# 138 unread row-tiled matmuls ahead of the first max unit of a fused decoder layer

## The chip, the cores and the metric

One Trainium2 chip (trn2), all 8 cores of it. Each core runs the same program on 8 of the 64 batch rows. The metric is the device time in microseconds (us) of the slowest core.

## The reference

A post-norm decoder layer over x of 64 x 256 x 256 (batch, tokens, features), all in float32:

```python
x = _layernorm(x + _L0_attn_ref(x, Wq, bq, Wk, bk, Wv, bv, Wp, bp))   # 16 heads of 16, causal softmax
x = _layernorm(x + _L0_xattn_ref(x, ctx_1024))                        # one head, 77 keys, causal mask, no projections
x = _layernorm(x + _L0_ffn_ref(x, weight))                            # x @ (ternary(weight) * scale).T
```

with

```python
attn = einsum('bhsd,bhtd->bhst', q, k) / sqrt(16);  attn = softmax(where(causal, attn, -inf))
y = einsum('bhst,bhtd->bhsd', attn, v) ... @ Wp.T + bp
scores = einsum('bqd,bkd->bqk', query, value) - 1e9 * (not causal);  result = softmax(scores) @ value
scale = max(mean(abs(weight)), 1e-5);  w_ternary = clip(round(weight / scale), -1, 1)
```

## The kernel before, in words

A core works through its 8 batch rows n in a software pipeline. Every engine runs a list of steps that is written out by hand (`ORDER`), each step being a small function that waits on semaphores and issues its instructions; the engines meet only in those semaphores. Engines execute their streams in order.

The steps of one batch row that matter here:

- `xT_hi`, `xT_lo` (ScalarE and POOL or DVE, L491, L271) split x transposed into a rounded part in fp32r and the rest; the weights are split in the same way into `wT_hi` and `wT_lo` (L482, L599), from `w_raw`.
- `qk` (TensorE, L798 to L816; the matmuls stand in the helper `three_passes`, L761) makes Q and K of half the heads (c is 0 or 1) with three fp32r passes over two feature blocks into `ps_head`: 12 matmuls of 256 columns. Batch row 0 has some matmuls on a zero tile `idle` ahead of it (`stay_warm`, L775). `v` does the same for the values.
- `qk_hi`, `rest`, `qk_mid`, `low` split Q and K into three bf16 parts (ScalarE L501, DVE L634, ScalarE L508, POOL or DVE L285).
- `stack` (SP, L340 to L355; the DMAs are issued in the helper `put`, L279) copies these parts by DMA into stacked tiles `q_stack` and `k_stack`: 96 rows hold six products of parts, 30 more rows hold the causal mask (`load_masks`, L328), and two rows hold the row maxima. There are three such pairs of tiles, for three batch rows under way. For batch row 0, `first_stack` does it in two halves on SP, and `stack_k` puts five of the parts of each half through POOL's queue.
- `max_unit` (TensorE, L833 to L851) multiplies stacked Q with stacked K for the row maxima: 12 units a batch row, four bf16 matmuls each (L849), into two banks `ps_max` in turn. Its first unit for a batch row waits for the masks and for the stacks (`need_stack`, L223); DVE reads each bank (`maxr`, L648), and a unit waits until the one two before it has been read.
- `negmax` (POOL, L423 and L426) negates the maxima of six units, `mT` (TensorE, L861) transposes them, `mT_copy` (ScalarE, L525) copies them, and `mrow` (SP, L361) puts them by DMA into the two rows of `q_stack`.
- `st` (TensorE, L878) multiplies the stacks once more, now with maxima, into the banks `ps_st`; `exp` (ScalarE, L533), `sel` (POOL, L411) and `av` (`attend`, TensorE, L903) follow. `attend` gives each of four heads 32 columns of the array (`tile_position`).
- `proj`, the norms, the cross attention (`h1T`, `score` L943, `pT`, `xav` L960) and the ternary layer (`ffn` L980) close a batch row.

The orders around the change, as the lists have them:

```python
"tensor": "qk*2 bias_row v qk max*6 mT qk max*2 abs_sum max*2 v st max*2 st*3 mT st*2 qk av max*2 av ..."
"sync":   "load_xT*3 load_rest load_masks first_stack load_masks load_x first_stack load_x*2 load_xT mrow stack "
          "load_ctx mrow load_xT load_masks stack mrow*2 ..."
"scalar": "xT_hi w_hi*4 qk_hi qk_mid qk_hi qk_mid xT_hi v_copy qk_hi mT_copy xT_hi qk_mid qk_hi qk_mid v_copy exp*6 ..."
```

So TensorE does qk of batch row 0 (both halves), the row of the output bias (`bias_row`, L794 and L795, plain f32), v of row 0, the first half of qk of row 1, and then the first six max units; SP issues, after the stacks of row 0, two loads of x (L316), one of xT (L305), the first `mrow` (L361), and then the whole stack of row 1. The tiles of the change are `w_raw` (f32), `wT_hi[0]` (fp32r), `idle` (bf16, zeros) and the banks `ps_max` and `ps_st`.

Of the kernel before, what the change touches and what calls it, by code (L numbers as in the profile page):

```python
# [26 lines left out]
P = 128  # L27
# [92 lines left out]
def decoder_layer(nc, x, xT, ctx_in, ctxT_in, weights, vectors, bp, out):  # L120
    B, S, E = x.shape
# [11 lines left out]
    with ExitStack() as ctx:  # L133
        def sb(name, shape, dt=F32):
            return ctx.enter_context(nc.sbuf_tensor(name, shape, dt))

        def bank(name):
            return ctx.enter_context(nc.psum_tensor(name, [P, 512], F32))
# [6 lines left out]
        ps_tail, ps_max, ps_st = ([bank(f"{n}{i}") for i in range(2)] for n in ("ps_tail", "ps_max", "ps_st"))  # L145
# [11 lines left out]
        idle = sb("idle", [P, 512], BF16)  # L157
        w_raw = sb("w_raw", [P, 5, EC, E])
        wT_hi = [sb(f"wT_hi{i}", [P, EC, E], F32R) for i in range(4)]
# [63 lines left out]
        def need_stack(eng, n, c):  # L223
            b, turn = n % SBUF, n // SBUF
            if n == 0:
                eng.wait_ge(q_in[b][c], (PRODUCTS + (c == 0)) * D)
                eng.wait_ge(k_in[b][c], D)
                eng.wait_ge(k_early[c], (PRODUCTS - 1) * D)
            else:
                first = PRODUCTS if b == 0 else PRODUCTS + 1  # L230
                eng.wait_ge(q_in[b][1], (first + turn * (PRODUCTS + 1)) * D)
                eng.wait_ge(k_in[b][1], ((1 if b == 0 else PRODUCTS) + turn * PRODUCTS) * D)
# [523 lines left out]
        def _(pe):  # L756
# [73 lines left out]

            def max_unit(n, k):  # L833
                unit, c, qq, u = UNITS * n + k, k // 6, k % 6 // 3, k % 3
                if k == 0 and n < SBUF:
                    pe.wait_ge(mask_in[n], 2 * D)
                if k % 6 == 0:
                    need_stack(pe, n, c)
                if unit - 1 > 0:
                    pe.wait_ge(max_ok, unit - 1)  # L840
                qs, ks = stack[n % SBUF]
                first, second = slice(0, P), slice(P, S)
                for j in range(4):
                    if u == 0:
                        r, queries, keys, depth = 4 * qq + j, first, first, P
                    else:
                        r, queries, keys, depth = (4 * qq + 2 * u - 2 + j // 2, second,
                                                   *((first, KROWS), (second, P))[j % 2])
                    last = pe.matmul(ps_max[k % 2][:, P * j:P * j + P], qs[0:depth, r, c, queries],  # L849
                                     ks[0:depth, r, c, keys], start=True, stop=True)  # L850
                last.then_inc(mm_max, 1)  # L851
# [121 lines left out]
            def ffn(n, k):  # L973
                stay_warm_last(n, WARM_LAST["ffn"])
                pe.wait_ge(h2T_lo_ok, n + 1)
                for t in range(T):
                    tok = slice(t * P, (t + 1) * P)
                    passes = [(part, c) for c in range(EC) for part in (h2T_hi, h2T_lo)]
                    for at, (part, c) in enumerate(passes):
                        last = pe.matmul(ps_tail[n % 2][:, t * E:(t + 1) * E], part[:, n % 2, c, tok], wfT[:, c, :],  # L980
                                         start=(at == 0), stop=(at == len(passes) - 1))
                last.then_inc(mm_ffn, 1)

            run("tensor", dict(qk=qk, v=v, max=max_unit, mT=mT, st=st, av=attend, proj=proj, h1T=h1_T, score=score, pT=p_T,
                               xav=xav, h2T=h2_T, ffn=ffn, abs_sum=abs_sum, bias_row=bias_row))

# [45 lines left out]
```

## Time and profile before

| | us |
|---|---|
| median of 2 runs | 250.03 (249.15 to 250.9) |
| profiled execution: span of the slowest core (core 2) | 248.4 |
| spans of the eight cores | 246.6 to 248.4 |
| TensorE busy with matmuls (PE) | 193.8 (78%) |
| TensorE busy with weight loads (PEld) | 150.7 (61%) |
| DVE, ScalarE (ACT), POOL busy | 165.7, 126.8, 142.0 |

The profiled execution is known by its span alone, from the first instruction to the last; the time of a run counts some 1.6 us more around it (median less span). PE stands for TensorE's matmuls, PEld for its weight loads, DVE for VectorE, ACT for ScalarE, POOL for GpSimd, SP for SyncE; SPq is the time in which SP issues DMAs. An f32 matmul appears as two instructions, each with a weight load; fp32r, bf16 and transposes as one. The end of a matmul is modelled, so what counts is the distance from start to start: of a merged row of several matmuls, its length less one duration, by the number of distances. A clock of 1.00 is the full granted clock of TensorE (2.4 GHz), 0.50 its lower level (1.2 GHz). Times of rows are from the start of the span.

### The profile page before, as it was taken

How to read it: one execution, taken by the hardware profiler on the slowest of the kernel's cores; microseconds unless marked ns; L12 is line 12 of the kernel's file. 1: busy time of each engine (PE TensorE's matmuls, PEld its weight loads, DVE VectorE, ACT ScalarE, POOL GpSimd, SP SyncE). 2: the span in 40 equal slices, each digit the busy share in tenths (PEclk: the TensorE clock that was granted, in tenths of full speed). 3: DMA queues.
4: the chain of work that ended last, by engine and by line, in shares of the span. 5: the costliest groups of instructions: out<-in, count | busy, mean ns of one | idle time of the engine just before them, and what ended most of it. 6: DMA issues, size and time to landing. Idle time of an engine off the chain costs nothing.

```text
span 248.4 us, 5278 instructions; the slowest of 8 cores (246.6 to 248.4 us)
## 1 busy us (share of the span) xinstructions
PE 193.8 (78%) x1836; PEld 150.7 (61%) x1840; DVE 165.7 (67%) x423; ACT 126.8 (51%) x285; POOL 142.0 (57%) x277
## 2 busy tenths in 40 slices
PE   7478668387659939997997997799769989779580
PEld 2266455265457738875975885678557767466270
DVE  4432754149446824886796998289749999887844
ACT  4332235138047625756785873187427788555410
POOL 7446093208917834664884698339527969841402
PEclk9756997979979985999999999589979999999857
DMA  6785869969926990896399299119941102110012
GB/s 151 216 161 110 154 190 117 130 114 121 123 30 137 116 106 7 104 119 76 70 128 193 54 126 122 17 46 131 118 97 53 44 4 67 30 42 1 26 61 84
DMA packets 26473, 23.58 MB, mean 95 GB/s; under 512 B 3238, under 2 KB 24623, under 8 KB 26447
## 3 DMA queue, kind: packets, MB, share of 16 engines
q1 hardware_dynamic: 26127, 22.59, 59.3%
q0 software_dynamic: 320, 0.66, 1.1%
q8 instruction: 15, 0.25, 0.5%
q14 instruction: 11, 0.09, 0.2%
HBM read 6.77 MB, written 2.10 MB: 36 GB/s over the span
## 4 chain that ended last, share of the span: by engine, by line
PE 32%; DMA 25%; SPq 19%; ACT 7%; DVE 7%; issue 6%; POOL 3%; DVEq 0%; POOLq 0%; ACTq 0%
SPq L279 16%; DMA q_stack<-parts 13%; DMA k_stack<-parts 6%; PE ps_head L761 6%; PE ps_st L878 5%; PE ps_max L849 5%; PE ps_av L903 3%; PE ps_tail L943 2%; PE ps_tail L980 2%; PE ps_tail L768 2%; DMA q_stack<-negmax_t 2%; DMA w_raw<-in_weights 2%; PE ps_tail L761 2%; POOL rstd L465 2%; ACT h L548 2%
## 5 line engine op out<-in xcount | busy, mean ns | idle before, releaser
L648 DVE TENSOR_REDUCE rowmax<-ps_max 128x2 f32<-128x512 f32 (+1 forms) x96 | 61.7, 678 | 42.7 <-PE ps_max L849 42.5
L411 POOL TENSOR_SCALAR_AFFINE_SELECT probs<-probs 128x256 f32<-128x256 f32 (+1 forms) x96 | 46.5, 498 | 45.9 <-ACT probs L533 44.9
L533 ACT ACTIVATE probs<-ps_st 128x512 f32<-128x512 f32 x96 | 54.1, 594 | 23.3 <-PE ps_st L878 23.2
L849 PE MATMUL ps_max<-k_stack,q_stack 128*128 128x128 bf16 (+1 forms) x384 | 36.6, 233 | 26.9 <-DMA q_stack<-parts 12.9
L849 PEld LDWEIGHTS ps_max<-k_stack,q_stack 128*128 128x128 bf16 (+1 forms) x384 | 26.4, 104 | 34.2 <-DMA q_stack<-parts 14.2
L878 PE MATMUL ps_st<-q_stack,k_stack 98*128 98x256 bf16 (+1 forms) x256 | 35.7, 264 | 2.8 <-DMA q_stack<-negmax_t 1.7
L465 POOL TENSOR_TENSOR rstd<-vareps,neg_half 128x2 f32<-128x2 f32 x24 | 17.2, 718 | 24.4 <-DVE negmean L717 24.4
L501 ACT ACTIVATE parts<-ps_head,vecs 128x256 bf16<-128x256 f32 x32 | 13.4, 468 | 32.9 <-DMA k_stack<-parts 20.2
L761 PE MATMUL ps_head<-xT_hi,wT_hi 128*128 128x256 f32 x64 | 21.8, 340 | 7.5 <-DVE rest L634 2.8
L903 PE MATMUL ps_av<-probs,v_ext 128*32 128x128 f32 (+1 forms) x512 | 26.6, 337 | 0.0
L878 PEld LDWEIGHTS ps_st<-q_stack,k_stack 98*128 98x128 bf16 x256 | 19.8, 105 | 9.6 <-ACT probs L533 3.4
L634 DVE SCALAR_TENSOR_TENSOR rest<-ps_head,vecs,parts 128x256 f32<-128x256 f32 x32 | 13.9, 477 | 16.2 <-ACT parts L501 16.2
L548 ACT ACTIVATE h<-h,shift,rstd 128x256 f32<-128x256 f32 x32 | 17.4, 592 | 6.7 <-POOL shift L468 6.6
L761 PEld LDWEIGHTS ps_head<-xT_hi,wT_hi 128*128 128x128 f32 x64 | 14.3, 223 | 10.7 <-issue 10.6
L761 PE MATMUL ps_head<-xT_lo,wT_hi 128*128 128x256 f32 x64 | 20.1, 313 | 0.0
L761 PE MATMUL ps_head<-xT_hi,wT_lo 128*128 128x256 f32 x64 | 19.9, 310 | 0.0
L903 PEld LDWEIGHTS ps_av<-probs,v_ext 128*32 128x32 f32 x512 | 14.0, 111 | 9.4 <-issue 1.9
L285 POOL TENSOR_TENSOR parts<-rest,parts 128x512 bf16<-128x512 f32 x14 | 16.1, 1162 | 0.4 <-ACT parts L508 0.3
L761 PEld LDWEIGHTS ps_head<-xT_lo,wT_hi 128*128 128x128 f32 x64 | 14.3, 224 | 0.0
L761 PEld LDWEIGHTS ps_head<-xT_hi,wT_lo 128*128 128x128 f32 x64 | 14.2, 222 | 0.0
L658 DVE STREAM_TRANSPOSE y_raw<-ps_av 128x512 f32<-128x512 f32 x16 | 11.4, 711 | 4.3 <-PE ps_av L903 4.1
L768 PE MATMUL ps_tail<-ident,h 128*128 128x128 f32 x64 | 10.7, 297 | 3.9 <-ACT h L548 3.5
(103 smaller groups left out, 416.9 us busy)
## 6 DMA issues: line engine op xcount, KB each, us to landing
q_stack<-parts SPq DMA_DIRECT2D x42, 128.0 KB
k_stack<-parts SPq DMA_DIRECT2D x42, 128.0 KB, 6.6
xT_raw<-in_xT SPq DMA_DIRECT2D x8, 256.0 KB, 4.8
xt<-in_x SPq DMA_DIRECT2D x8, 256.0 KB, 5.5
out<-o_sb SPq DMA_DIRECT2D x8, 256.0 KB, 2.2
w_raw<-in_weights SPq DMA_DIRECT2D x5, 256.0 KB, 4.8
k_stack<-mask_wide SPq DMA_DIRECT2D x3, 256.0 KB, 7.1
q_stack<-parts SPq DMA_DIRECT2D x12, 64.0 KB
```

Source lines behind the costliest of these rows:

```text
L279: eng.dma_start(stack[n % SBUF][i][DH * at:DH * at + DH, :, chunks, :], parts[:, part, i, chunks, :])\
L285: eng.tensor_tensor(out=parts[:, 2, :, c, :], in0=rest[:, c], in1=parts[:, 1, :, c, :], op=ALU.subtract)\
L411: pool.affine_select(out=part, in_=part, compare_op=ALU.is_ge, fill=0.0, base=0, pattern=[[0, heads], [1, P]], channel_multiplier=-1).then ...
L465: pool.tensor_tensor(out=rstd[:, b, ln], in0=vareps[:, b, ln], in1=neg_half[:, :], op=ALU.pow).then_inc(rstd_ok[ln], 1)
L533: act.activation(probs[:, g % 2, k % 6, :], ps_st[k % 2][:, :], ACT.Exp, scale=SCALE).then_inc(exp_ok, 1)
L548: last = act.activation(z[:, t, :], z[:, t, :], ACT.Identity, bias=shift[:, n % 2, ln, t:t + 1], scale=rstd[:, n % 2, ln, t:t + 1])
L648: dve.tensor_reduce(dst, ps_max[k % 2][:, :].rearrange("p (j c) -> p j c", c=cols), axis=AX.X, op=ALU.max, negate=True).then_inc(max_ok, 1)
L761: last = pe.matmul(dst, a, m, start=(at == 0), stop=(at == len(passes) - 1))
L768: last = pe.transpose(ps_tail[n % 2][:, (c * T + t) * P:(c * T + t + 1) * P], src[:, n % 2, t, c * P:(c + 1) * P], ident[:, :])
L849: last = pe.matmul(ps_max[k % 2][:, P * j:P * j + P], qs[0:depth, r, c, queries], ks[0:depth, r, c, keys], start=True, stop=True)
L878: last = pe.matmul(ps_st[k % 2][:, at:at + queries.stop - queries.start], ks[0:KROWS + 2, 4 * qq + j, c, keys], qs[0:KROWS + 2, 4 * qq + j ...
L903: last = pe.matmul(ps_av[HW * j:HW * j + HW, qq * S + kb * P:qq * S + S], v_ext[:, n % 2, kb, R * c + 4 * qq + j, :], pr, start=(kb == 0), ...
```

## The change

A function `warm_rows` is added, and TensorE calls it once, at the head of the first max unit (batch row 0, unit 0), before that unit's waits. It issues 138 matmuls whose results nobody reads, into banks that later matmuls start afresh. In each set the operands go round the groups of rows (32 or 64 partitions at a time), and the banks go round with them; a matmul over fewer than 128 rows uses that group of rows of the array.

```diff
+            def row_tiled(banks, rows, times, left, right, width):
+                for i in range(times):
+                    at = rows * (i % (P // rows))
+                    pe.matmul(banks[i % len(banks)][:, 0:width], left[at:at + rows], right[at:at + rows],
+                              start=True, stop=True)
+
+
+            def warm_rows():
+                four = [ps_max[0], ps_max[1], ps_st[0], ps_st[1]]
+                f, fr = w_raw[:, 0].rearrange("p c e -> p (c e)"), wT_hi[0][:, :, :].rearrange("p c e -> p (c e)")
+                bf = idle
+                row_tiled(four, 32, 24, f[:, 0:P], f[:, 0:S], S)
+                row_tiled(four, 32, 24, f[:, 0:P], f[:, 0:P], P)
+                row_tiled(four, 32, 24, fr[:, 0:P], fr[:, 0:S], S)
+                row_tiled(four, 32, 24, bf[:, 0:P], bf[:, 0:S], S)
+                row_tiled(four, 32, 24, bf[:, 0:P], bf[:, 0:P], P)
+                row_tiled(four[:2], 64, 12, f[:, 0:P], f[:, 0:S], S)
+                row_tiled(four[:1], 128, 6, f[:, 0:P], f[:, 0:S], S)
+
+
             def max_unit(n, k):
                 unit, c, qq, u = UNITS * n + k, k // 6, k % 6 // 3, k % 3
+                if unit == 0:
+                    warm_rows()
                 if k == 0 and n < SBUF:
                     pe.wait_ge(mask_in[n], 2 * D)
                 if k % 6 == 0:
                     need_stack(pe, n, c)
```

S is 256 and P is 128. The sets in order: 24 matmuls in f32 over 32 rows with 256 moving columns, 24 in f32 with 128, 24 in fp32r with 256, 24 in bf16 with 256, 24 in bf16 with 128 (bf16 on the zeros of `idle`), 12 in f32 over 64 rows with 256, and 6 in f32 over all 128 rows with 256. The stationary operand has 128 columns in all of them.

## Rows read from the trace of the kernel before

**Rows 1.** Cores: us from first to last instruction, mean granted TensorE clock.

```profile
core 2: 248.4 us, clock 0.897
```

**Rows 2.** The page's part 4: shares of the chain that ended last, by engine.

```profile
PE 32%; DMA 25%; SPq 19%; ACT 7%; DVE 7%; issue 6%; POOL 3%; DVEq 0%; POOLq 0%; ACTq 0%
```

**Rows 3.** That chain in order of time, core 2: start, length (us), what.

```profile
31.76 0.47 SPq L305
...
32.27 0.70 SPq L361
...
34.39 0.60 SPq L279
...
41.53 8.19 DMA k_stack<-parts
...
49.97 0.71 PE ps_max L849 x8
```

**Rows 4.** Timeline of TensorE, core 2: start, us, line; idle before in brackets.

```profile
25.24 0.28 PE L761 MATMUL ps_head<-xT_hi,wT_lo 128*128 128x256 f32 x1
25.36 0.63 PE L849 MATMUL ps_max<-k_stack,q_stack 128*128 128x128 bf16 x8
...
30.12 0.23 PE L861 MATMUL ps_av<-ident_b,negmax 128*32 128x128 bf16 x1 [0.73 <-POOL negmax L426]
...
49.97 0.71 PE L849 MATMUL ps_max<-k_stack,q_stack 128*128 128x128 bf16 x8 [4.51 <-DMA k_stack<-parts]
```

**Rows 5.** Timeline of ScalarE, core 2.

```profile
30.39 0.27 ACT L525 ACTIVATE negmax_t<-ps_av 32x128 bf16<-32x128 bf16 x1 [3.99 <-PE ps_av L861]
...
32.50 0.84 ACT L501 ACTIVATE parts<-ps_head,vecs 128x256 bf16<-128x256 f32 x2 [0.80 <-DMA k_stack<-parts]
```

**Rows 6.** Timeline of TensorE, core 3.

```profile
20.67 0.63 PE L849 MATMUL ps_max<-k_stack,q_stack 128*128 128x128 bf16 x8
...
25.43 0.23 PE L861 MATMUL ps_av<-ident_b,negmax 128*32 128x128 bf16 x1 [0.73 <-POOL negmax L426]
```

**Rows 7.** Windows, core 2: five engines busy (x), PEclk, DMA share, GB/s.

```profile
15.00:20.00 5.00, 5.00 (x17) 3.25 (x16) 2.29 (x5) 1.99 (x4) 1.12 (x3) 0.50 0.63 113
...
25.00:30.00 5.00, 3.20 (x31) 1.90 (x30) 4.20 (x8) 0.84 (x2) 0.36 (x2) 1.00 1.05 180
30.00:35.00 5.00, 2.78 (x25) 2.41 (x26) 1.89 (x5) 2.77 (x6) 3.81 (x5) 1.00 0.62 178
```

**Rows 8.** Timeline of TensorE, core 2, at five places.

```profile
16.50 1.91 PE L794 MATMUL ps_tail<-w_raw,bv_bc 128*128 128x256 f32 x4
...
24.05 0.28 PE L761 MATMUL ps_head<-xT_lo,wT_hi 128*128 128x256 f32 x1
24.17 0.28 PE L761 MATMUL ps_head<-xT_hi,wT_lo 128*128 128x256 f32 x1
...
120.26 0.86 PE L903 MATMUL ps_av<-probs,v_ext 128*32 128x256 f32 x16
121.05 0.35 PE L849 MATMUL ps_max<-k_stack,q_stack 96*128 96x128 bf16 x3
...
222.51 1.12 PE L943 MATMUL ps_tail<-ctxT,h1T 128*128 128x77 f32 x8 [0.74 <-ACT h1T L556]
```

**Rows 9.** Lines by form, TensorE's matmuls: busy us, mean ns, idle before.

```profile
L849 PE MATMUL ps_max<-k_stack,q_stack 128*128 128x128 bf16 x256 | 33.5, 232 | 22.4 <-DMA q_stack<-parts 12.9 <-DMA k_stack<-parts 8.4 <-DVE rowmax L648 0.6
...
L943 PE MATMUL ps_tail<-ctxT,h1T 128*128 128x77 f32 x64 | 8.7, 279 | 0.8 <-ACT h1T L556 0.7
...
L794 PE MATMUL ps_tail<-w_raw,bv_bc 128*128 128x256 f32 x4 | 1.9, 632 | 0.0
```

**Rows 10.** Timeline of SP's issuing, core 2.

```profile
30.61 1.10 SPq L316 DMA_DIRECT2D xt<-in_x  x2
31.76 0.47 SPq L305 DMA_DIRECT2D xT_raw<-in_xT  x1
```

**Rows 11.** Timeline of TensorE's weight loads, core 2.

```profile
24.05 0.19 PEld L761 LDWEIGHTS ps_head<-xT_hi,wT_lo 128*128 128x128 f32 x1
24.18 0.19 PEld L761 LDWEIGHTS ps_head<-xT_hi,wT_hi 128*128 128x128 f32 x1
```

## The prediction

> **What bounds the kernel now.** I read first the spans of the cores [rows 1]: the eight lie within 1.8 us of each other, and the profiled one (core 2) is the slowest, 248.4 us. The shown times are 249.15 and 250.9, median 250.03, so some 1.6 us lie around the span; I work with differences in the span and add them to the median. A measurement here tells about 2% (5 us) from no change. Second the shares of the chain that ended last [rows 2]: TensorE has only a third of it, transfers a quarter, SP's issuing (SPq) a fifth. No engine is the bound over the whole span, so the stage has to be read by itself.
>
> That stage runs from 25 to 50 us. In the chain in order of time [rows 3] it is SP that carries it: one issue after the other, through the x and xT loads, the row maxima of batch row 0 (L361, at 32.27) and the stacks of batch row 1, the last issued at 41.53; that one lands 8.19 us later, and only then does TensorE start the maxima of batch row 1, at 49.97, after 4.51 us of idle time [rows 3, 4]. TensorE's work of 25 to 45 us hangs on that SP chain at one point: SP's L361 waits for the row maxima, which need the first six max units, the negate on POOL, the transpose mT on TensorE (30.12) and its copy on ScalarE (30.39, 0.27 long) [rows 4, 5].
>
> **Where the added block stands.** It comes ahead of max unit 0, in TensorE's own stream, which is in order. The reader should look at what stands ahead of that unit now: the last pass of the second batch row's qk starts at 25.24, the first max at 25.36, with no idle time named between them [rows 4]. On core 3, the earliest, it is the same at 20.67 [rows 6], and the other six show no idle time there either. So the wait on Q and K is already met when TensorE comes to it: there is no hole to fill, and every microsecond of the block delays all that follows on TensorE. The block itself waits for nothing: its operands were read by passes before it.
>
> **What the block costs.** An f32 matmul is two instructions in this trace (two calls of L794 give x4). So: A 24 f32 matmuls over 32 rows and 256 columns, 48 instructions; B the same over 128 columns, 48; C 24 fp32r, 256 columns; D 24 bf16, 256; E 24 bf16, 128; F 12 f32 over 64 rows, 48/2 = 24 instructions; G 6 f32 over 128 rows, 12.
>
> Pace of one instruction if they go one after the other at 2.4 GHz:
> - f32, 256 columns: L794 ran at granted clock 0.50 [rows 7], (1.91 - 0.63)/3 = 0.427 us from start to start [rows 8, 9], so 0.213 at full clock.
> - f32, up to 128 columns: L943 streams only 77 columns, yet takes (1.12 - 0.28)/7 = 0.120 [rows 8, 9]. Two passes over 77 columns would be 0.064 at the rate above, so there the weight load sets the pace. 128 columns stream for 0.107, so 0.120 for B too.
> - fp32r, 256: 24.05 to 24.17, 0.12 [rows 8]. bf16, 128: (0.63 - 0.23)/7 = 0.057 [rows 4, 9]; 256 columns twice that, 0.114.
>
> In series: A 48 x 0.213 = 10.2, B 48 x 0.120 = 5.8, C 24 x 0.12 = 2.9, D 24 x 0.114 = 2.7, E 24 x 0.057 = 1.4, F 24 x 0.213 = 5.1, G 12 x 0.213 = 2.6: 30.7 us. That is the upper end.
>
> But A to E go round four groups of 32 rows, each into a bank of its own, and F round two of 64. No row of this kernel has several row groups in flight (L795 has one). The nearest is attend (L903), four groups of 32 columns side by side: 16 f32 instructions, half with 256 and half with 128 columns, from 120.26 until the next starts at 121.05, 0.79 us [rows 8]. In series that is 8 x 0.213 + 8 x 0.107 = 2.56, so it gains 3.24 of a possible 4. With 3.24 for A to E and half of it for F: 10.2, 5.8, 2.9, 2.7 and 1.4 give 23.0/3.24 = 7.1, F 5.1/1.62 = 3.1, G 2.6: 12.8 us. The full four and two would give 5.8 + 2.6 + 2.6 = 11.0, the lower end. Against the short ones speaks that attend's 49 ns (0.79/16) is the quickest pace of a load with its matmul that the trace has; held to that, B becomes 2.4 instead of 1.8 and C, D and E 1.2 each instead of 0.9, 0.8 and 0.4: 2.1 us more. I take 14.0, between the two. The Trainium skill ("TensorE: Matmul & The Clock Gate", Measured speedup vs the span model) gives 3.07 for four row groups of 32; by it the sum would be 7.5 + 3.1 + 2.6, some 13 us, as an estimate, and no run here shows it yet.
>
> **What of it is on the path.** On core 2, with the block X long, mT's copy ends at 30.66 + X; SP issued L361 at 32.27, so 1.6 us of X are covered by SP's own issuing. The next stop is the high part of batch row 1's second half, which SP puts at 34.39; on ScalarE it starts at 32.50 and takes 0.84 [rows 3, 5]. Left where it is against the rest, it would allow 34.39 - 33.34 = 1.05 us; but what it waited for is the transfer of k_stack (0.80), which with X to spare is long down. I take 1.4 us, between 1.05 and 1.6. What is late next is everything SP issues from L361 on: the stacks of batch row 1, and by them all later batch rows; nothing in the chain after 50 us is slack that could take it up. While SP waits, the two x loads and the xT load (three of 256 KB, issued from 30.61 on) [rows 3, 10] come down alone. Now, at 178 GB/s [rows 7], they would take 4.4 us, until about 36, and so lie beside the first stack transfers from 34.39. That returns between 0 and 1.7 us of the 8.19; I take 0.5, since the chain is bound by issuing until 41.53. The block's own instruction fetch and the changes of tile shape I cost at nothing, they are a few among 204 instructions; up to 1 us if a change of shape empties the array each time.
>
> Shift: 14.0 - 1.4 - 0.5 = 12.1. Time: 250.0 + 12.1 = 262 us. With the block between 11.0 and 16, 258 to 264. Cores that start earlier have more cover, as core 3 with mT at 25.43 [rows 6]; the late one sets the end.
>
> **Rivals** (time = 248.1 + X, with the same 1.9 taken off).
> 1. Within a row group the weight load is not hidden behind the matmul before it. Then each instruction costs load and stream, four groups side by side: A 12 x (0.213 + 0.120) = 4.0, B 12 x 0.227 = 2.7, C 6 x 0.227 = 1.4, D and E 6 x 0.171 and 6 x 0.114 = 1.7 (a bf16 load at the whole 0.057), F and G 4.0 each: 17.8 us, 266 us. Against it: on the whole array fp32r goes at 0.12 per matmul, with loads starting at the same pace (0.19 long, 24.05 to 24.18) [rows 11] while the matmul of 24.05 (0.28) is under way on the same rows [rows 8]; load and stream in series would be some 0.23. In the Trainium skill (the same page, Part 3, The mechanism) a weight load overlaps running matmuls only when the row group differs; this trace differs from that on the full array, and of groups of 32 rows it shows nothing.
> 2. The loads of all row groups go one behind the other: every f32 or fp32r instruction at least 0.120, every bf16 one 0.057: (48 + 48 + 24) x 0.120 + 48 x 0.057 + F 24 x 0.120 + G 2.6 = 22.6 us, 271 us. For it: L943 shows that a load of 128 f32 columns takes its 0.12 when no matmul is long enough to cover it; L903's loads are of 32 columns and say nothing on 128.
> 3. No two row groups run at once: 30.7 us, 279 us. Against it: attend's 3.24.
> 4. The clock. Core 2 ran at 0.50, the 1.2 GHz level, through 15 to 20 us although TensorE was busy for all 5.00 us [rows 7]; at half clock all through, the block is about 27 us, 275 us; over a part of the block, as much less. Against it: at 25 the clock is at 1.00 and the block leaves TensorE no pause.
> 5. Not slower: the block keeps the clock at 2.4 GHz through what follows. TensorE has 32% of the chain, 79 us, at a mean clock of 0.897 [rows 1, 2]; that is 0.206 of the time at the lower level, 16 us of the chain, of which at most half, 8 us, can come back. With the 11 us of the lower end it is 250.0 + 11.0 - 1.9 - 8 = 251 us. It decides only if the clock never falls again, and it falls in pauses such as the 4.51 us ahead of 49.97, which the block doesn't remove. That the change does nothing (matmuls not issued, or hidden behind the wait) needs an idle stretch ahead of 25.36, and there is none.
>
> **Chances.** Forecast, block of 11 to 16 us: 0.52. Rival 1: 0.14. Rival 2: 0.15. Rival 3: 0.07. Rival 4 for most of the block: 0.06. Rival 5, or hidden: 0.06. The range of 8 in 10 goes from 256.5 (3 us of cover more than I count) to 274, past rivals 1 and 2; it leaves out rival 3, part of 4, and 5. Slower by over 2% (above 255) is 0.94, within 2% 0.05, faster 0.01.
>
> **What would show it.** Right: in the profile of after, some 204 instructions of the new line in one stretch of 13 to 15 us from about 25 (21 to 25 by core), A near 3 us, G near 2.6, no idle time ahead of the first; SP at L361 waiting some 12 us for mT's copy; the first max of batch row 1 near 62. The pace of A to E names the rival: an f32 instruction of A each 0.07 us for the forecast, 0.08 for rival 1 (and G at 0.33 each), 0.12 in both A and B for rival 2, 0.21 in A for rival 3. Granted clock 0.5 in the block is rival 4. Wrong altogether: L361 as early as before, or the later stages drawing together by more than 2 us.

## The result and the profile after

The changed kernel took 263.25 us (262.84 to 263.67), before 250.03: ratio 1.0506, 95% interval 1.0451 to 1.0562, or 11.3 to 14.0 us. The forecast was 262 us. The profiled execution's slowest core is core 7, with a span of 261.1 us against 248.4 [rows 1]. The time agrees with the forecast, but two terms of its sum were off in opposite ways, as the rows show, so part of the agreement is luck. The sets are called A to G as in the prediction.

The block first: the timeline of TensorE on core 7, the whole of it cut to the first instructions of each set.

```profile
24.14 0.28 PE L761 MATMUL ps_head<-xT_hi,wT_lo 128*128 128x256 f32 x1
24.36 0.48 PE L836 MATMUL ps_max<-w_raw 32*128 32x256 f32 x2
...
24.89 0.38 PE L836 MATMUL ps_max<-w_raw 32*128 32x256 f32 x2
24.90 0.38 PE L836 MATMUL ps_st<-w_raw 32*128 32x256 f32 x2
25.11 0.38 PE L836 MATMUL ps_max<-w_raw 32*128 32x256 f32 x2
...
27.05 0.27 PE L836 MATMUL ps_max<-w_raw 32*128 32x128 f32 x2
...
27.16 0.28 PE L836 MATMUL ps_max<-w_raw 32*128 32x128 f32 x2
...
28.30 0.36 PE L836 MATMUL ps_max<-wT_hi 32*128 32x256 f32 x2
...
29.10 0.29 PE L836 MATMUL ps_max<-idle 32*128 32x256 bf16 x2
...
29.76 0.23 PE L836 MATMUL ps_max<-idle 32*128 32x128 bf16 x2
...
29.89 0.23 PE L836 MATMUL ps_max<-idle 32*128 32x128 bf16 x2
...
29.95 0.22 PE L836 MATMUL ps_max<-idle 32*128 32x128 bf16 x2
...
30.26 5.65 PE L836 MATMUL ps_max<-w_raw 64*128 64x256 f32 x36
35.74 0.62 PE L871 MATMUL ps_max<-k_stack,q_stack 128*128 128x128 bf16 x8
...
40.50 0.23 PE L883 MATMUL ps_av<-ident_b,negmax 128*32 128x128 bf16 x1 [0.73 <-POOL negmax L426]
...
59.49 1.01 PE L871 MATMUL ps_max<-k_stack,q_stack 128*128 128x128 bf16 x8 [4.12 <-DMA k_stack<-parts]
```

No idle time stands ahead of the block or of the max unit behind it, as [rows 4] had none. The block lasts from 24.36 to 35.74, 11.4 us, on this core. By set, from start to start: A 2.69, B 1.25, C 0.80, D 0.66, E 0.50, F and G together 5.48. Four f32 instructions of A begin every 0.215 us (24.89 to 25.11), the pace that the prediction took for one instruction over all rows (0.213): the four row groups run fully side by side. Four of B begin every 0.11 us, though each loads 128 f32 columns, so the loads of the groups run side by side too; and E's 24 instructions take 21 ns each with the change to F counted in, four in some 0.06 us (29.89 to 29.95) within the set, far under attend's 49 ns.

The block isn't equally long on every core: 11.3 to 13.0 us, 12.0 on average. On core 6 TensorE pauses inside set E, and the profile names no wait for it, only "issue":

```profile
31.23 0.23 PE L836 MATMUL ps_st<-idle 32*128 32x128 bf16 x2 [1.48 <-issue]
```

The same instruction has such a pause on core 0 (0.32 us), and on one to four cores in three other runs with the whole block. The prediction put the block's own instruction fetch at nothing; whether this is the fetch, no run shows.

The clock and TensorE's share in the same stretch, in windows (busy time of the five engines, granted clock, DMA share, GB/s). The first two lines are core 7, with full clock throughout; the third is core 2.

```profile
25.00:30.00 5.00, 5.00 (x154) 4.87 (x150) 0.00 (x0) 0.30 (x1) 0.00 (x0) 1.00 0.93 152
30.00:35.00 5.00, 5.00 (x54) 4.13 (x44) 0.00 (x0) 0.00 (x0) 0.00 (x0) 1.00 0.58 172
...
30.00:35.00 5.00, 5.00 (x31) 3.97 (x28) 0.00 (x0) 0.00 (x0) 0.00 (x0) 0.81 0.66 148
```

In this profile four of the eight cores, 0 to 3 (one die of the chip), have a granted clock of 0.81 over long stretches, which no other profile here shows; on cores 2 and 3 it begins inside the block, and theirs last 12.9 and 12.8 us.

What it does to SP, in the timeline of SP's issuing on core 7:

```profile
30.42 0.46 SPq L305 DMA_DIRECT2D xT_raw<-in_xT  x1
41.06 1.42 SPq L361 DMA_DIRECT2D q_stack<-negmax_t  x2
42.52 0.61 SPq L347 DMA_DIRECT2D q_stack<-zero_rows  x1
...
47.16 2.47 SPq L279 DMA_DIRECT2D q_stack<-parts  x2
...
51.55 0.58 SPq L279 DMA_DIRECT2D k_stack<-parts  x1
```

SP stands idle from 30.88 to 41.06, where before it went from L305 to L361 without a pause [rows 3]. In the chain in order of time one of the two issues at 47.16 takes 1.84 us by itself. The stacks' last transfer, issued at 51.55, takes 7.70 us and releases the first max of batch row 1:

```profile
47.16 1.84 SPq L279
...
51.55 7.70 DMA k_stack<-parts
...
59.49 1.01 PE ps_max L871 x8
```

Over the eight cores that unit begins at 58.75 on average, 9.6 us later than before (49.13; core 2's 49.97 is in [rows 4]). From there to the end of the span it is 199.6 us on average against 198.3. On cores 4 to 7 alone the unit begins 10.2 us later, and the way to the end is 198.7 us against 198.3. So the stage of the block gave some 10 us, and the rest of the measured difference came later, on single cores: core 7 needs 261.1 - 59.49 = 201.6 us there, cores 4 to 6 197.5 to 197.9. The other execution of this measurement (263.67 us) has one such core too: core 4 with a span of 261.9 us, the other seven 255.1 to 257.7.

### The profile page after: what moved, and what is told of

It reads as the page before. It is cut to its first block, busy times and chain, and to the rows that moved or that the text cites. A ratio compares the mean times of both kernels' runs of the same rounds, so it can differ in the third digit from the quotient of the medians.

```text
span 261.1 us, 5690 instructions; the slowest of 8 cores (253.8 to 261.1 us)
## 1 busy us (share of the span) xinstructions
PE 207.9 (80%) x2044; PEld 164.2 (63%) x2044; DVE 166.0 (64%) x423; ACT 127.5 (49%) x285; POOL 142.1 (54%) x277
## 4 chain that ended last, share of the span: by engine, by line
PE 40%; DMA 23%; SPq 14%; ACT 7%; DVE 7%; issue 5%; POOL 3%; DVEq 0%; POOLq 0%; ACTq 0%
SPq L279 13%; DMA q_stack<-parts 13%; PE ps_head L761 8%; PE ps_st L900 6%; DMA k_stack<-parts 6%; PE ps_max L871 5%; PE ps_max L836 4%; PE ps_av L925 3%; PE ps_tail L768 2%; PE ps_tail L965 2%; PE ps_tail L1002 2%; DMA w_raw<-in_weights 2%; DVE rowmax L648 2%; PE ps_tail L761 2%; DMA q_stack<-negmax_t 2%
## 5 line engine op out<-in xcount | busy, mean ns | idle before, releaser
L533 ACT ACTIVATE probs<-ps_st 128x512 f32<-128x512 f32 x96 | 54.3, 595 | 23.4 <-PE ps_st L900 23.1
L871 PE MATMUL ps_max<-k_stack,q_stack 128*128 128x128 bf16 (+1 forms) x384 | 37.3, 235 | 26.1 <-DMA q_stack<-parts 10.1
L871 PEld LDWEIGHTS ps_max<-k_stack,q_stack 128*128 128x128 bf16 (+1 forms) x384 | 27.1, 105 | 33.1 <-issue 13.2
L501 ACT ACTIVATE parts<-ps_head,vecs 128x256 bf16<-128x256 f32 x32 | 13.5, 472 | 32.6 <-DMA k_stack<-parts 19.0
L761 PE MATMUL ps_head<-xT_hi,wT_hi 128*128 128x256 f32 x64 | 22.4, 350 | 7.2 <-DVE wT_lo L599 3.0
L925 PE MATMUL ps_av<-probs,v_ext 128*32 128x128 f32 (+1 forms) x512 | 26.6, 337 | 0.0
L761 PEld LDWEIGHTS ps_head<-xT_hi,wT_hi 128*128 128x128 f32 x64 | 15.0, 234 | 9.8 <-issue 9.6
L761 PE MATMUL ps_head<-xT_lo,wT_hi 128*128 128x256 f32 x64 | 20.7, 323 | 0.0
L761 PE MATMUL ps_head<-xT_hi,wT_lo 128*128 128x256 f32 x64 | 20.6, 322 | 0.0
L423 POOL TENSOR_TENSOR negmax<-rowmax,zeros 128x16 bf16<-128x16 f32 x16 | 3.5, 219 | 24.5 <-DVE rowmax L648 24.4
L761 PEld LDWEIGHTS ps_head<-xT_lo,wT_hi 128*128 128x128 f32 x64 | 14.9, 233 | 0.0
L761 PEld LDWEIGHTS ps_head<-xT_hi,wT_lo 128*128 128x128 f32 x64 | 14.9, 233 | 0.0
L525 ACT ACTIVATE negmax_t<-ps_av 32x128 bf16<-32x128 bf16 x16 | 4.1, 257 | 20.8 <-PE ps_av L883 20.7
```

The source lines that it names most:

```text
L533: act.activation(probs[:, g % 2, k % 6, :], ps_st[k % 2][:, :], ACT.Exp, scale=SCALE).then_inc(exp_ok, 1)
L761: last = pe.matmul(dst, a, m, start=(at == 0), stop=(at == len(passes) - 1))
L925: last = pe.matmul(ps_av[HW * j:HW * j + HW, qq * S + kb * P:qq * S + S], v_ext[:, n % 2, kb, R * c + 4 * qq + j, :], pr, start=(kb == 0), ...
```

## The experiments

Theory 1: the block delays the maxima of batch row 0, and by SP's L361 everything from batch row 1 on, by its length less what SP's own issuing covers (1.9 us); and, since the profile of before had eight equal cores and that of after had not, it also lets early differences between the cores through to the end. Each expectation names its rival. All times below are beside runs of the kernel before on the same chip (250.5 to 251.3 us).

**The change again.** No edit.

> The changed kernel once more, as the yardstick for the others on this chip. Its profile showed a block of 11.4 us and a first max of batch row 1 that was 9.5 us later, but an end 13 us later. Theory 1 (the block delays the stage by its length less 1.9 us, and with SP's cover used up the early differences between cores reach the end): ratio 1.04 to 1.055, spans of the eight cores 4 to 8 us apart, against 1.8 us before. Rival (a cost beyond the delay that each core pays alike): the same ratio, but spans within 2 us of each other.

261.34 us, ratio 1.0441 (1.0409 to 1.0472), 10.8 us more. The first max of batch row 1 begins at 59.32 on average, 10.2 us later; from there to the end it is 197.5 us. The ratio is as expected; the spread, 255.7 to 258.7, 3.0 us, is neither theory 1's 4 to 8 nor the rival's 2. The block is 11.3 to 11.7 us on seven cores and 12.8 on core 4, 1.20 of it the pause in set E, and the clock is 1.00 through it on all eight. The intervals of the two measurements share only 1.0451 to 1.0472, 11.3 to 11.8 us. The longer way from batch row 1 to the end, in the first profile, wasn't repeated, so nothing shows that it belongs to the block.

**Does the spread between cores belong to the block?** The kernel before, once more.

> The kernel before once more, for a second profile of its eight cores. Theory 1 as first put (SP's issuing evens out the early differences between the cores, and the block takes that away): the first maxima of batch row 0 start over a range of 4 to 5 us by core, those of batch row 1 within 2 us, and the eight spans lie within 2 to 3 us, as in the first profile. Rival (the spans differ by 5 us or more without any block, by what happens after batch row 1, and the first profile's 1.8 us was chance): spans 4 us or more apart with batch row 1 starting within 2 us.

Ratio 1.0008 (0.9977 to 1.0039). The cores view of its profile:

```profile
core 0: 244.1 us, clock 0.934
core 1: 239.1 us, clock 0.916
...
core 6: 248.8 us, clock 0.903
```

The spans lie 9.7 us apart without any block, 4.7 without core 1, and in 43 more executions of the kernel before they are never less than 2.7 us apart. The 1.8 us of the first profile were chance, and the half of theory 1 that spoke of the spread has fallen. Of the rival one part missed: the first maxima of batch row 1 start over 3.7 us (46.89 to 50.55) and not within 2. From there to the end it is 197.0 us on average, and only 192.1 on core 1.

**Only the length, or what is in it?** 53 plain bf16 matmuls on zeros.

```diff
-                row_tiled(four, 32, 24, f[:, 0:P], f[:, 0:S], S)
...
-                row_tiled(four[:1], 128, 6, f[:, 0:P], f[:, 0:S], S)
+                for i in range(53):
+                    pe.matmul(four[i % 4][:, :], bf[:, 0:P], bf[:, :], start=True, stop=True)
```

> In place of the block, 53 bf16 matmuls of 512 columns over all rows on the zero tile, 53 x 0.215 = 11.4 us: the same length with no row groups, no f32 and no data. Theory 1 (only the length counts): as the changed kernel within 1.5 us, 261 to 265 us. Rival (real data or the row groups take the clock down later, which would be the surplus of 3.7 us): 258 to 260 us, with a higher mean granted clock.

261.93 us, ratio 1.0471 (1.0424 to 1.0517), which can't be told from 1.0441. Row groups, types and data show no cost beyond their length; by the two intervals one of up to some 2 us could hide.

**Side by side or one after the other?** All five sets over 32 rows in the first group of rows.

```diff
-                    at = rows * (i % (P // rows))
+                    at = rows * (i % (P // rows)) if rows > 32 else 0
```

> The same 138 matmuls, but the five sets over 32 rows all use the first group of rows. If the four groups ran side by side because of their positions, these sets go one after the other now: 48 x 0.213 + 48 x 0.12 + 24 x 0.12 + 24 x 0.11 + 24 x 0.057 = 23 us in place of 5.9, so the block is 28 us and the time 278 to 282 us. Rival (matmuls into different banks overlap whatever their rows): unchanged, 262 to 264 us.

297.69 us, ratio 1.1875 (1.1833 to 1.1917): the rival falls, and the block (25.60 to 73.46 on core 2) is some 20 us longer than the 28 expected. Timeline of TensorE on core 2, then windows (columns as above):

```profile
25.60 1.13 PE L836 MATMUL ps_max<-w_raw 32*128 32x256 f32 x4
...
27.43 1.02 PE L836 MATMUL ps_max<-w_raw 32*128 32x256 f32 x4
28.30 1.02 PE L836 MATMUL ps_st<-w_raw 32*128 32x256 f32 x4
...
31.87 1.91 PE L836 MATMUL ps_max<-w_raw 32*128 32x256 f32 x4
33.58 1.91 PE L836 MATMUL ps_st<-w_raw 32*128 32x256 f32 x4
...
73.46 0.62 PE L871 MATMUL ps_max<-k_stack,q_stack 128*128 128x128 bf16 x8
```

```profile
25.00:30.00 5.00, 5.00 (x26) 4.28 (x25) 0.00 (x0) 0.84 (x2) 0.00 (x0) 0.99 0.93 165
30.00:35.00 5.00, 5.00 (x13) 3.82 (x13) 0.00 (x0) 0.00 (x0) 0.00 (x0) 0.50 0.59 173
...
65.00:70.00 5.00, 5.00 (x26) 3.94 (x26) 0.00 (x0) 0.00 (x0) 0.00 (x0) 0.50 0.00 0
70.00:75.00 5.00, 4.45 (x28) 3.08 (x26) 1.12 (x2) 0.00 (x0) 0.00 (x0) 0.92 0.00 0
```

Four instructions take 0.87 us at full clock, 0.217 each: one group alone goes at the serial pace, with the weight load hidden behind the matmul ahead of it. Then the clock falls to the 1.2 GHz level and the four take 1.71. The engine is busy for all of its time, and still the clock stays down until the sets over 64 and 128 rows are under way: F begins at 65.31 on core 2, and the clock is back between 70.5 and 71. What that hangs on, the next two runs try.

**Does a long f32 block over all rows lose the clock too?**

```diff
+                row_tiled(four, 128, 66, f[:, 0:P], f[:, 0:S], S)
```

in place of the seven sets.

> In place of the block, 66 f32 matmuls over all 128 rows, 132 instructions, 28.4 us at 2.4 GHz. With the five sets in one row group (297.7 us) the granted clock fell to 0.50 some 3 us into the block on every core and stayed there, though the engine was busy throughout. If that comes from using one group of rows alone, the clock here stays at 1.00 and the time is 250.5 + 28.4 - 0.6 = 277 to 280 us. Rival (a long dense f32 block takes the clock down on all cores whatever rows it uses): 0.50 again, a block of some 50 us, 295 to 302 us.

276.1 us, ratio 1.1021 (1.096 to 1.1082), 24.1 to 27.1 us for a block of 28.5, just under the range of 277 to 280. (With one group the fall came 4.3 us into the block on core 2, at 29.9, rather than 3.) The clock holds at 1.00 (windows of core 3):

```profile
25.00:30.00 5.00, 5.00 (x27) 4.43 (x26) 0.00 (x0) 0.84 (x2) 0.00 (x0) 1.00 1.06 164
...
45.00:50.00 5.00, 5.00 (x25) 4.41 (x24) 0.00 (x0) 0.00 (x0) 0.00 (x0) 1.00 0.00 0
```

**Two row groups.**

```diff
-                    at = rows * (i % (P // rows))
+                    at = rows * (i % (P // rows) % 2)
```

> The five sets over 32 rows go round two groups of rows in place of four. Side by side by group: half the pace of four, A 5.2, B 2.6, C 1.5, D 1.3 and E 0.8 us at clock 1.00, the block 16.9 us, the time 5.5 us above the changed kernel, 266 to 270 us. If the granted clock falls as it did with one group, the block is 25 to 28 us and the time 275 to 279 us. Rival (two groups share nothing): 23 us for the five sets, 280 us or more.

267.44 us, ratio 1.0677 (1.0606 to 1.0749). Two lines of A on core 7, and the windows:

```profile
26.03 0.60 PE L836 MATMUL ps_st<-w_raw 32*128 32x256 f32 x4
26.46 0.60 PE L836 MATMUL ps_max<-w_raw 32*128 32x256 f32 x4
```

```profile
25.00:30.00 5.00, 5.00 (x47) 4.38 (x47) 0.00 (x0) 0.84 (x2) 0.00 (x0) 1.00 1.08 172
30.00:35.00 5.00, 5.00 (x84) 4.87 (x82) 0.00 (x0) 0.00 (x0) 0.00 (x0) 1.00 0.67 149
```

Four instructions in 0.43 us, half the pace of four groups and double that of one; the block is 17.0 us (16.9 expected), and the clock stays at 1.00. In these runs only the block with matmuls confined to one group of 32 rows fell to 0.50. What in the chip ties the clock to the row groups is not shown.

**Less of it, and twice.** First only the first two sets.

```diff
                 row_tiled(four, 32, 24, f[:, 0:P], f[:, 0:S], S)
                 row_tiled(four, 32, 24, f[:, 0:P], f[:, 0:P], P)
-                row_tiled(four, 32, 24, fr[:, 0:P], fr[:, 0:S], S)
...
-                row_tiled(four[:1], 128, 6, f[:, 0:P], f[:, 0:S], S)
```

> Only the first two sets (96 f32 instructions over 32 rows, 3.9 us in the profile). Theory 1: first max of batch row 1 later by 3.9 - 1.9 = 2.0 us, end later by 2 to 4 us, 252 to 254 us. Rival (a fixed cost of some 3.7 us that comes with any block): 255.5 to 257 us.

253.55 us, ratio 1.0108 (1.0071 to 1.0145): no fixed cost. The block is 4.14 us long and delays the first max of batch row 1 by 1.8 us on average.

Then only the two bf16 sets.

```diff
-                row_tiled(four, 32, 24, f[:, 0:P], f[:, 0:S], S)
-                row_tiled(four, 32, 24, f[:, 0:P], f[:, 0:P], P)
-                row_tiled(four, 32, 24, fr[:, 0:P], fr[:, 0:S], S)
                 row_tiled(four, 32, 24, bf[:, 0:P], bf[:, 0:S], S)
                 row_tiled(four, 32, 24, bf[:, 0:P], bf[:, 0:P], P)
-                row_tiled(four[:2], 64, 12, f[:, 0:P], f[:, 0:S], S)
-                row_tiled(four[:1], 128, 6, f[:, 0:P], f[:, 0:S], S)
```

> Only the two bf16 sets (48 matmuls, 1.16 us in the profile). Theory 1 (SP's own issuing covers the first 1.4 us or so of any delay of the first maxima): no change, ratio 0.997 to 1.004, and SP's L361 starts right after the xT load (L305) on nearly every core. Rival (the block is paid microsecond for microsecond from the first): 251.7 us, ratio 1.0047 or more.

252.92 us, ratio 1.0069 (1.0037 to 1.0101), 0.9 to 2.5 us: theory 1 missed here, and the total is the rival's. SP did run on from L305 into L361 on all eight cores, the longest pause 0.12 us; on core 7, in its timeline:

```profile
31.02 0.46 SPq L305 DMA_DIRECT2D xT_raw<-in_xT  x1
31.53 1.44 SPq L361 DMA_DIRECT2D q_stack<-negmax_t  x2
33.01 0.61 SPq L347 DMA_DIRECT2D q_stack<-zero_rows  x1
34.80 0.60 SPq L279 DMA_DIRECT2D q_stack<-parts  x1
```

But the put at 34.80 waited 1.2 us for ScalarE's L501, which in the chain waits for a transfer of `k_stack` (29.26, 4.52 long); before, it followed L347 at once (33.73 + 0.61 to 34.39 in the same chain as [rows 3]). The first max of batch row 1 is 0.4 us later on average, for a block of 1.1. The same unit of the slowest core lay at 49.97 and at 50.55 in the two profiles of the kernel before and at 51.00 here, so the stage shows 0.4 to 1.0 of the 1.7 us. From there to the end it is 199.1 us on average against 198.3 and 197.0; nothing shows that this part belongs to the block.

And the block two times.

```diff
                 if unit == 0:
                     warm_rows()
+                    warm_rows()
```

> The whole block two times over, 22.8 us. Theory 1 (after the cover is used up, one for one): 11.4 us above the changed kernel, 272 to 274 us. Rival (each microsecond of block costs 1.16, as the 13.2 us of the first measurement over 11.4): 275.5 to 277 us.

273.66 us, ratio 1.0976 (1.0891 to 1.1061), 22.3 to 26.6 us for two blocks of 22.8 us in all, 22.8 to 24.2 by core: one for one; between theory 1 and the rival the interval does not decide, but with the 10.8 us of the single block the 1.16 has lost its ground.

**The same work where a hole is.** Ahead of the first max unit of batch row 1 (TensorE idles there for 4.51 us on core 2 [rows 4]), the first two sets, and then the whole block.

```diff
-                if unit == 0:
+                if unit == UNITS:
+                    pe.wait_ge(max_ok, UNITS)
+                    pe.wait_ge(exp_ok, 6)
                     warm_rows()
```

> The first two sets (3.9 us) moved ahead of the first max unit of batch row 1, where TensorE idles 4 to 4.5 us for the stacks; two waits that are long met keep them behind the reads of the banks. Theory 1 (a block costs only where no idle time covers it): the idle time ahead of that unit falls to under 1 us and the time stays, ratio 0.996 to 1.004, against the 1.0108 of the same sets ahead of the first unit of batch row 0. Rival (the matmuls cost wherever they stand, by the clock or by what follows): ratio 1.008 to 1.016.

251.66 us, ratio 1.0025 (0.9991 to 1.0058). On core 3 the block runs from 47.54 to the max unit, which starts with no idle time named:

```profile
51.47 0.28 PE L836 MATMUL ps_st<-w_raw 32*128 32x128 f32 x2
51.68 0.63 PE L868 MATMUL ps_max<-k_stack,q_stack 128*128 128x128 bf16 x8
```

> The whole block (11.4 us) ahead of the first max unit of batch row 1, behind the same two waits. Theory 1: the hole there covers its 4.1 to 4.5 us and the rest is paid, 7 us, 257 to 259.5 us, ratio 1.025 to 1.035. Rival (paid in full wherever it stands): 261 to 263 us.

257.23 us, ratio 1.0284 (1.0201 to 1.0368), 7.1 us as worked out: 11.4 less the hole. On four cores the pause in set E makes the block 12.2 to 12.8 us; on core 1, without one, it stands from 45.74 to 57.10 (its last two sets in one row here):

```profile
45.74 0.48 PE L836 MATMUL ps_max<-w_raw 32*128 32x256 f32 x2
...
51.61 5.65 PE L836 MATMUL ps_max<-w_raw 64*128 64x256 f32 x36
57.10 0.62 PE L873 MATMUL ps_max<-k_stack,q_stack 128*128 128x128 bf16 x8
```

The same instructions cost 10.8 us ahead of unit 0 and 7.1 us ahead of unit 12, the two sets 2.7 us and no change that can be told.

## Why the prediction came out as it did, step by step

- No hole ahead of the block: right. The wait on the stacks is met when TensorE comes to it, and the two runs with the block in a real hole show what the difference is worth.
- Its price is its length alone: right within the noise (plain zeros of the same length).
- The row groups run side by side: right; with one group 0.217 us an instruction, with two 0.108, with four 0.054.
- The length, 14.0 us: mis-sized, 11.4 measured. Two terms failed: the ratio 3.24 taken from attend, which gave 12.8, and the 1.2 us added on top of it for attend's 49 ns as the quickest pace. A to E took 5.9 us where they would take 23.0 in series, a ratio of 3.9; the whole is close to the lower end of 11.0, and leaves 0.4 us for the changes of shape. The trace of before had shown it, in a row where two of attend's groups follow each other (timeline of TensorE, core 2):

```profile
109.34 1.51 PE L903 MATMUL ps_av<-probs,v_ext 128*32 128x256 f32 x32
110.78 0.64 PE L849 MATMUL ps_max<-k_stack,q_stack 96*128 96x128 bf16 x8
```

The 32 instructions take 1.44 us, 45 ns each, so 49 ns was not the quickest pace. Where 16 alone take 0.79 [rows 8], the second 16 add 0.65, a ratio of 3.9 against their 2.56 in series. The other 0.14 us are the start and end of a short group, and 24 matmuls in a row pay that once. The Trainium skill ("TensorE: Matmul & The Clock Gate", Measured speedup vs the span model) has 3.07 for a pack of four row groups; these long streams, at 3.9, go beyond it.

- The block's own instruction fetch at nothing: right on the core that ended last, not on all. The unexplained pause in set E is 0.3 to 1.5 us on one or two cores of the two profiles of the change.
- What is on the path, length less 1.9 us: right in the stage, to about a microsecond. Averages over the cores: blocks of 12.0 and 11.6 us gave 9.6 and 10.2 us, 11.4 of plain zeros gave 9.5, 17.0 gave 14.7, 23.4 gave 20.9 and 4.1 gave 1.8. But its parts were not as put. The half microsecond to come back from emptier transfers was taken back again: from L361 to the first max of batch row 1 it was 17.70 us (32.27 to 49.97, [rows 3]) and is 18.43 (41.06 to 59.49). The last transfer is 0.5 us shorter (7.70 against 8.19), but SP needs 10.5 us (41.06 to 51.55) in place of 9.3 (32.27 to 41.53) for the issues up to it. What makes the difference is the single issue of 1.84 us at 47.16; all eight cores of both profiles of the change have such a one in this stretch, and no core of the two profiles of before has. No wait is named for it; the middle parts that it moves were done on ScalarE (L508) by 44.90, and its cause stays open.
- From stage to whole: with the right length the sum is 250.0 + 11.4 - 1.9 = 259.5 us. The first measurement is 3.7 us above that, and the second, 10.8 us over before, 1.3 us. What lies between is the part after batch row 1. It takes 197.0 to 199.6 us on average over the cores in these profiles, with single cores at 192.1 (the kernel before again) and 203.7 (core 1 of the first profile of the change, with its granted clock of 0.81). At the two usual levels it goes with the granted clock: core 7 of that profile needs 201.6 us at a mean of 0.90 from there on, cores 4 to 6 197.5 to 197.9 at 0.92, the core of 192.1 has 0.94. Length times clock is 180.6 to 182.1 on all of these. Whether the clock makes the core late or its waits let the clock fall was not tried. The block was costed too long and this part at nothing; the two errors of opposite sign put 262 beside 263.25, and that is luck.
- Rival 1, loads not hidden within a row group: out, in one group too (0.217 against the 0.333 it needs); so the rule of the Trainium skill cited there (the same page, Part 3, The mechanism) is not what this chip did on 32 rows either. Rival 2, loads one behind the other: out, B's instructions come every 27 ns. Rival 3: out. Rival 4, the clock: not on the core that ended last, where it stayed at 1.00, but real; cores 2 and 3 of the same profile had 0.81 in the block, and it lasted some 1.4 us longer there; and the run with one group fell to 0.50. Rival 5, that the block gives time back later: nothing of it seen; the part after batch row 1 is as long as before.

## What to carry to other kernels

Unread matmuls are free only in idle time of TensorE that a row names; a wait in the code is not a hole, and a block set ahead of one that is already met costs its whole length, less what the issuing engine downstream covers (1.4 to 2.5 us here, for blocks of 4 us and more). Row-tiled sets could be priced here at the serial pace of one group divided by the groups in flight, loads included. A total that agrees is not a sum that agrees: compare term by term, and look at the clock of every core and run the kernel twice before explaining the last 2 us.

## What was not expected of the hardware

TensorE busy in every window, but with matmuls over the first 32 rows only, fell from 1.00 to 0.50 granted clock between 29 and 30 us on the profiled core (the block began at 25.60) and stayed there for some 41 us; with two groups in turn, four, or all 128 rows blocks of 11 to 28 us never took it to 0.50, and but for the 0.81 on one die in one profile it stayed at 1.00. And the loads of 128 f32 columns, which set a pace of 0.12 us over all rows [rows 8], run four at a time when each is for its own group of rows.
